# Relative attention: maxima subtracted by GpSimd, full-row products together, bias rows of 256 values

### What does this kernel compute?

```python
def _L0_attn_ref(x, Wqkv, bqkv, Wr, br):
    import math
    import jax, jax.numpy as jnp
    import numpy as np
    HEADS = 16
    REL_WINDOW = 128
    b, s, d = x.shape
    h = HEADS
    hd = d // h
    w = REL_WINDOW
    scale = math.sqrt(d / h)
    qkv = (x @ Wqkv.T + bqkv).reshape(b, s, h, 3 * hd)
    q, k, v = jnp.split(qkv, 3, axis=-1)
    q = q.transpose(0, 2, 1, 3)
    k = k.transpose(0, 2, 1, 3)
    v = v.transpose(0, 2, 1, 3)
    content = jnp.einsum('bhik,bhjk->bhij', q, k) / scale
    idx = jnp.arange(s)
    offsets = jnp.clip(idx[None, :] - idx[:, None], -w, w) + w
    rp = jnp.einsum('bhik,rk->bhir', q, Wr) + br
    pos = jnp.take_along_axis(rp, jnp.broadcast_to(offsets, (b, h, s, s)), axis=-1)
    attn = jax.nn.softmax(content + pos, axis=-1)
    out = jnp.einsum('bhij,bhjk->bhik', attn, v)
    return out.transpose(0, 2, 1, 3).reshape(b, s, d)
```

### Which lines change?

The maxima are subtracted by GpSimd, in SBUF, ahead of the transposes, in place of the split, the turned maxima and the products with -1. The bias product has 256 columns in every tile; the columns behind them, where the distance is clipped, are stored once as zeros, and VectorE adds the last value there with four small operations on a triangle (three tiles of four). ScalarE makes both copies of the bias values; rp has four buffers. TensorE takes both pairs of a kind together, and the transposes last. Stored bias rows are 400 values apart.

```diff
-RW = 511
+RW = 400
...
-    AHEAD, LEAD, BEHIND = 6, 3, 1
+    AHEAD, LEAD, SHIFT, BEHIND = 6, 3, 2, 1
...
-    COLS, WV = 383, HEADS * 16 + 16
+    COLS, WV = 256, HEADS * 16 + 16
 
...
-            pair = (n + 1) // 2
-            return ("m", pair) if 0 <= pair < NS // 2 else None
+            return None
         kind, b = EVEN.get(n % SLOTS), n // SLOTS
         if kind == "t":
             return (kind, (b - 1) * TILES + (n % SLOTS - 6) // 2) if 0 <= b - 1 < NB else None
         return (kind, b + 1) if kind and 0 <= b + 1 < NB else None
 
-    def biases(it):
-
-        return COLS if it < TILES - 1 else 255
+    def fixes(n):
+
+        return n // 4 * 12 + 4 * min(n % 4, 3)
 
...
-        for pair in range(2):
-            for kind, u in (("R", n + AHEAD), ("S", n + LEAD), ("T", n)):
+        for kind, u in (("R", n + AHEAD), ("S", n + LEAD), ("T", n)):
+            for pair in range(2):
                 if live(u):
                     ring[kind, u, pair] = len(ring)
...
-        rp = st.sb("rp", [128, 2, 4, 384])
+        rp = st.sb("rp", [128, 4, 4, COLS])
         pos = st.sb("pos", [128, TILES, 4, T])
         t = st.sb("t", [128, 4, 4, T])
-        mx = st.sb("mx", [128, 2, 2, 4])
-        mr = st.sb("mr", [128, 2, 2, 4])
-        mz = st.sb("mz", [128, 2, 2, 4, 32], BF16)
-        mrow = st.sb("mrow", [128, 2, 2, 128], BF16)
+        mx = st.sb("mx", [128, 4, 4])
...
-                    sp.wait_ge(rel_taken_a, n + 1)
-                    sp.wait_ge(rel_taken_v, n + 1)
+                    sp.wait_ge(rel_taken, 2 * n + 2)
                     if n >= 4:
                         sp.wait_ge(pos_in[it], 16 * (n // 4))
                     else:
-                        sp.wait_ge(cleared, 64)
-                    sp.dma_start(plain_rows(it, 128, biases(it)), rp[:, n % 2, :, 0:biases(it)]).then_inc(rel_stored[it], 16)
+                        sp.wait_ge(cleared, 128)
+                    sp.dma_start(plain_rows(it, 128, COLS), rp[:, n % 4]).then_inc(rel_stored[it], 16)
 
...
-                def row_parts(pair):
-
-                    a = pair % 2
-                    pool.wait_ge(max_done, 8 * pair + 8)
-                    if pair >= 2:
-                        pool.wait_ge(misc_ready, misc_used["m", pair - 2] + 1)
-                    z = [mz[:, a, :, :, j] for j in range(3)]
-                    link(pool.tensor_copy(z[0], mx[:, a]))
-                    link(pool.tensor_tensor(mr[:, a], mx[:, a], z[0], ALU.subtract))
-                    link(pool.tensor_copy(z[1], mr[:, a]))
-                    pool.tensor_tensor(z[2], mr[:, a], z[1], ALU.subtract).then_inc(rows_split, 1)
+                def shift(n):
+
+                    for g in range(4):
+                        pool.wait_ge(max_done, 4 * n + g + 1)
+                        pool.tensor_scalar(t[:, n % 4, g], t[:, n % 4, g], mx[:, n % 4, g:g + 1], None, ALU.subtract
+                                           ).then_inc(shifted, 1)
 
                 for n in range(FIRST, LAST):
                     i, b = n % SLOTS, n // SLOTS + 1
-                    if n % 2 and task(n):
-                        row_parts(task(n)[1])
+                    if live(n + SHIFT):
+                        shift(n + SHIFT)
...
-                    pe.wait_ge(max_done, 4 * n + 2 * pair + 2)
+                    pe.wait_ge(shifted, 4 * n + 2 * pair + 2)
                     for e in range(2):
                         for j in range(TILES):
-                            pe.matmul(ps[:, e, j * 128:(j + 1) * 128], t[:, n % 4, 2 * pair + e, j * 128:(j + 1) * 128],
-                                      ident[:], start=(j == 0), stop=False, is_transpose=True, skip_group_check=True)
-                    if pair == 0:
-                        pe.wait_ge(rows_ready, n // 2 + 1)
-                    for e in range(2):
-                        r = 32 * (2 * pair + e)
-                        ins = pe.matmul(ps[:, e].rearrange("p (j i) -> p j i", j=TILES), minus[r:r + 3],
-                                        mrow[r:r + 3, n // 2 % 2, n % 2].unsqueeze(1).to_broadcast([3, TILES, 128]),
-                                        start=False, stop=True, skip_group_check=True)
+                            ins = pe.transpose(ps[:, e, j * 128:(j + 1) * 128], t[:, n % 4, 2 * pair + e, j * 128:(j + 1) * 128],
+                                               ident[:])
                     ins.then_inc(turned_ready, 1)
 
...
-                    if live(n + AHEAD):
-                        biases_of(n + AHEAD, 0)
-                    if live(n + LEAD):
-                        scores(n + LEAD, 0)
-                    if live(n):
-                        turned(n, 0)
-                    if n % 2 and task(n):
+                    for pair in range(2):
+                        if live(n + AHEAD):
+                            biases_of(n + AHEAD, pair)
+                    for pair in range(2):
+                        if live(n + LEAD):
+                            scores(n + LEAD, pair)
+                    if task(n):
                         misc(n)
                     if live(n - BEHIND):
                         values(n - BEHIND)
-                    if live(n + AHEAD):
-                        biases_of(n + AHEAD, 1)
-                    if live(n + LEAD):
-                        scores(n + LEAD, 1)
-                    if live(n):
-                        turned(n, 1)
-                    if n % 2 == 0 and task(n):
-                        misc(n)
+                    for pair in range(2):
+                        if live(n):
+                            turned(n, pair)
 
...
-                def take_biases(n):
-
-                    c = biases(n % 4)
-                    a_.wait_ge(rel_ready, 2 * n + 1)
-                    if n >= 2:
-                        a_.wait_ge(rel_stored[(n - 2) % 4], 16 * ((n - 2) // 4 + 1))
-                    a_.copy(rp[:, n % 2, 0:2, 0:c], psR[ring["R", n, 0] % RING][:, :, 0:c]).then_inc(rel_taken_a, 1)
+                def take_biases(n, pair):
+
+                    a_.wait_ge(rel_ready, 2 * n + pair + 1)
+                    if n >= 4 and pair == 0:
+                        a_.wait_ge(rel_stored[n % 4], 16 * (n // 4))
+                        a_.wait_ge(far_added, fixes(n - 3))
+                    a_.copy(rp[:, n % 4, 2 * pair:2 * pair + 2], psR[ring["R", n, pair] % RING][:, :, 0:COLS]
+                            ).then_inc(rel_taken, 1)
 
...
-                        take_biases(n + AHEAD)
-                    if live(n):
-                        probabilities(n, 0)
-                    if n % 2 and task(n):
-                        rows(n)
+                        take_biases(n + AHEAD, 0)
+                        take_biases(n + AHEAD, 1)
+                    if task(n):
+                        misc(n)
                     if live(n - BEHIND) and (n - BEHIND) % 4 == 3:
                         gather(n - BEHIND)
                     if live(n):
+                        probabilities(n, 0)
                         probabilities(n, 1)
-                    if n % 2 == 0 and task(n):
-                        misc(n)
 
...
                     if pair == 0:
                         v.wait_ge(pos_in[it], 16 * (n // 4 + 1))
+                        if it < TILES - 1:
+                            for g in range(4):
+                                right = pos[:, it, g, (it + 1) * 128:(it + 2) * 128]
+                                v.scalar_tensor_tensor(out=right, in0=later[:], scalar=rp[:, n % 4, g, COLS - 1:COLS],
+                                                       in1=right, op0=ALU.mult, op1=ALU.add).then_inc(far_added, 1)
                         if n >= 4:
                             v.wait_ge(turned_ready, 2 * (n - 3))
-                            if n % 2 == 0:
-                                v.wait_ge(rows_split, n // 2 - 1)
                     v.wait_ge(scores_ready, 2 * n + pair + 1)
+                    if it < TILES - 1:
+                        v.wait_ge(far_added, fixes(n) + 2 * pair + 2)
                     for e in range(2):
                         g = 2 * pair + e
                         v.tensor_tensor_reduce(out=t[:, n % 4, g], in0=psR[ring["S", n, pair] % RING][:, e], in1=pos[:, it, g],
                                                scale=1.0, scalar=-3e38, op0=ALU.add, op1=ALU.max,
-                                               accum_out=mx[:, n // 2 % 2, n % 2, g:g + 1]).then_inc(max_done, 1)
-
-                def take_biases(n):
-                    c = biases(n % 4)
-                    v.wait_ge(rel_ready, 2 * n + 2)
-                    if n >= 2:
-                        v.wait_ge(rel_stored[(n - 2) % 4], 16 * ((n - 2) // 4 + 1))
-                    v.tensor_copy(rp[:, n % 2, 2:4, 0:c], psR[ring["R", n, 1] % RING][:, :, 0:c]).then_inc(rel_taken_v, 1)
+                                               accum_out=mx[:, n % 4, g:g + 1]).then_inc(max_done, 1)
 
...
-                    if live(n + AHEAD):
```

(43 more changed lines are left out.)

### What did one profiled run look like?

One profiled execution on the slowest core, in us unless ns is written; L12 is line 12 of the kernel. 1 busy time (PEld: TensorE's weight loads), 2 busy tenths in 40 slices (PEclk: granted clock), 3 DMA queues, 4 the chain that ended last, 5 costly groups with the idle time before them and its releaser, 6 DMA issues. The chain is left out here.

```text
span 5141.8 us, 78397 instructions
## 1 busy us (share of the span) xinstructions
PE 3630.8 (71%) x26871; PEld 2271.8 (44%) x26910; DVE 2498.4 (49%) x6284; ACT 1689.8 (33%) x3293; POOL 1745.0 (34%) x2260
## 2 busy tenths in 40 slices
PE   7917999999887586389898486354535572888655
PEld 4904556666567364234343265252235350222234
DVE  4524335555543375544544365633343813777671
ACT  1703334444335121244444121232104110655411
POOL 4852112222158253433332144452026151211114
PEclk9956559988988697589999698667657655999855
DMA  4537558887644204122321302332033342111124
GB/s 146 81 78 213 162 166 244 254 241 223 193 123 51 69 11 132 43 67 53 75 54 39 84 9 90 97 88 65 0 105 63 93 96 81 56 62 60 61 81 96
DMA packets 476660, 515.10 MB, mean 100 GB/s; under 512 B 46166, under 2 KB 434076, under 8 KB 473948
## 3 DMA queue, kind: packets, MB, share of 16 engines
q1 hardware_dynamic: 397724, 432.65, 28.6%
q0 software_dynamic: 75104, 71.31, 7.7%
q10 hardware_dynamic: 3456, 6.29, 0.3%
HBM read 304.19 MB, written 236.21 MB: 105 GB/s over the span
## 5 line engine op out<-in xcount | busy, mean ns | idle before, releaser
L3489 ACT ACTIVATE a_pT<-a_psR 128x1024 f32<-128x1024 f32 x256 | 262.3, 1024 | 525.6 <-PE a_psR L3403 525.6
L3596 DVE CUSTOM_DVE_ANT_0 a_t<-a_psR,a_pos 128x512 f32<-128x512 f32 x512 | 332.3, 687 | 211.0 <-PE a_psR L3374 79.3
L1704 DVE TENSOR_REDUCE a_mx<-a_psR 128x2 f32<-128x1024 f32 x256 | 301.0, 1219 | 99.9 <-PE a_psR L1543 88.4
L3397 PE MATMUL a_psR<-a_ident,a_t 128*128 128x128 f32 x2048 | 339.2, 319 | 7.2 <-ACT a_pT L3489 6.0
L1635 ACT ACTIVATE a_pT<-a_psR 128x1024 f32<-128x1024 f32 x256 | 261.1, 1025 | 220.8 <-PE a_psR L1561 217.5
L3397 PEld LDWEIGHTS a_psR<-a_ident,a_t 128*128 128x128 f32 x2048 | 267.4, 162 | 102.0 <-issue 59.4
L3289 POOL CAST a_mz<-a_mx 128x8 bf16<-128x8 f32 x64 | 13.9, 218 | 755.1 <-DVE a_mx L3596 686.0
L4373 POOL DMA_INDIRECT X<-m_ys,m_xi x156 | 244.8, 1570 | 56.0 <-issue 44.6
L3605 DVE COPY a_rp<-a_psR 128x766 f32<-128x766 f32 (+1 forms) x128 | 113.7, 889 | 285.9 <-PE a_psR L3358 277.3
L1230 DVE TENSOR_REDUCE a_mx<-a_psR 128x1 f32<-128x512 f32 (+1 forms) x256 | 147.4, 618 | 169.2 <-PE a_psR L1012 168.6
L938 POOL TENSOR_SCALAR_AFFINE_SELECT a_pT<-a_pT 128x256 f32<-128x256 f32 (+1 forms) x192 | 104.4, 544 | 336.4 <-ACT a_pT L1117 330.6
(11 more groups left out here) (560 smaller groups left out, 9299.3 us busy)
## 6 DMA issues: line engine op xcount, KB each, us to landing
PR<-a_rp SPq DMA_DIRECT2D x96, 766.0 KB, 5.5
a_pos<-PR SPq DMA_DIRECT2D x64, 768.0 KB, 6.7
a_pos<-PR SPq DMA_DIRECT2D x64, 512.0 KB, 6.2
a_spreadi<-INV SPq DMA_DIRECT2D x32, 512.0 KB, 8.0
PR<-a_rp SPq DMA_DIRECT2D x32, 510.0 KB, 5.1
XS<-in_XS_fill_dram SPq DMA_DIRECT2D x6, 2574.0 KB, 13.4
m_xs<-XS SPq DMA_DIRECT2D x24, 528.0 KB, 5.5
r_wgu<-in_L_wgu_dram SPq DMA_DIRECT2D x64, 192.0 KB, 2.4
```

The costliest lines, as they stand in the source:

```text
L1704: v.tensor_reduce(mx[:, u // 4 % 2, u % 4, 2 * pair:2 * pair + 2], psR[x % RING][:], AX.X, ALU.max, negate=True).then_inc(max_done, 1)
L3397: pe.matmul(ps[:, e, j * 128:(j + 1) * 128], t[:, n % 4, 2 * pair + e, j * 128:(j + 1) * 128], ident[:], start=(j == 0), stop=False, is_tr ...
L3489: a_.activation(pT[:, n % PTB, 2 * pair:2 * pair + 2], psR[ring["T", n, pair] % RING][:], ACT.Exp).then_inc(exp_done, 1)
L3596: v.tensor_tensor_reduce(out=t[:, n % 4, g], in0=psR[ring["S", n, pair] % RING][:, e], in1=pos[:, it, g], scale=1.0, scalar=-3e38, op0=ALU ...
```

### What were the times without the change?

| | |
|---|---|
| time, median of 3 runs | 5035.83 us (5035.33 to 5109.89) |
| span of the profiled execution | 5141.8 us |
| PE busy | 3630.8 us, 71% |
| DVE busy | 2498.4 us, 49% |
| ACT busy | 1689.8 us, 33% |
| POOL busy | 1745.0 us, 34% |
| mean granted TensorE clock | 0.779 |
| the stage of the change, about | 400 to 1390 us of the span |

### Did it help?

Slower: a run takes 1.4% more time than it did.

| | before | after |
|---|---|---|
| time, median | 5048.98 us of 4 runs (5035.33 to 5109.89) | 5127.74 us of 4 runs (5122.83 to 5131.99) |
| ratio to before | 1 | 1.0143, 95% interval 1.0097 to 1.0189 |
| span of the profiled execution | 5141.8 us | 5121.2 us |
| stage, first exponential to last output addition | 963.8 us | 944.3 us |
| GpSimd busy in the whole program | 1745.0 us | 2487.1 us |

The kernel became 1.4% slower, where 2.2% faster was forecast. The two profiled executions stand the other way round from the times, because the one of before took 106 us more than the 5035.83 us that were its median before the prediction; so the lengths of the two traces are not to be compared, but what waits for what is.

What follows compares the result with a forecast made beforehand. TensorE was taken to bound the relative attention, busy 892.06 of 920 us; 155 us gross saved less 45 us for the exponential wait gave 110 us off, 4925 us predicted, range 4865 to 5020.

Steps and rivals of the forecast that it cites:

- GpSimd's subtraction, priced from its casts: GpSimd in the relative attention: 0.54 us per subtraction, four per row, 2.2 us of under 7.
- What comes off TensorE: Subtracting products 0.64 us, bias products 0.25, small maxima products about 0.1: 1.0 us a row at full clock.
- The narrower bias rows alone: TensorE's bias products, 256 columns for 383: 0.17 us a step to an estimated 0.11, saving 0.25 us a row.
- The wait behind the second exponential: TensorE's next scores wait for the second exponential in the three-buffer ring: 0.4 us lost per row, some 45 us.
- The clock: TensorE in the relative attention: mean granted clock 0.81, at which the 1.0 us saved a row becomes 1.2.
- the gross 155 us: TensorE's saving before losses: 1.2 us a row at clock 0.81, times 128 rows.
- the 7.6 us a row: Pace of the relative attention before the change, set by TensorE: 128 rows in some 920 us.
- Named as the other side: Queued bias rows or GpSimd's use of the shared memory port eat the gain: about 5050 us; no separate chance given.
- faster work would queue the transfers: Transfers, already busy 0.74 of the stage, queue the bias rows at a faster pace, so VectorE waits for them.
- GpSimd would stretch VectorE's 687 ns pass: GpSimd on the shared memory port lengthens VectorE's pass and eats the gain, giving about 5050 us.

### Why was the prediction wrong?

**The outcome and its cause.** The kernel became 1.4% slower because GpSimd became the engine that sets the pace of the stage: 512 subtractions of 1.58 us on the mean are 800 of its 944 us, and GpSimd was busy for 909 of 920 us, where it had been busy for 189. With the subtraction cut to a quarter of its columns the program took 4895 us instead of 5128; with the same full subtraction in a two-input form of 1.04 us, 4956; with it on VectorE, 4944. The other way round, the kernel before, given four idle subtractions a row on GpSimd, went from 5079 to 5311 us.

**The step that failed: GpSimd's subtraction, priced from its casts.** The prediction took 0.54 us an operation, four a row, 2.2 of under 7 us, and so saw no limit there. It measured 1.56 us (median), nearly three times as much: 6.3 us a row, 7.4 with the splits and transfer starts that GpSimd has beside it. The trace of the kernel before held more on this than the casts (512 values in each):

```profile
L938 POOL TENSOR_SCALAR_AFFINE_SELECT a_pT<-a_pT 128x512 f32<-128x512 f32 x64 | 45.6, 712 | 66.4 <-ACT a_pT L1117 65.6
...
L1972 POOL TENSOR_TENSOR a_h<-a_zn,a_gb 128x512 f32<-128x512 f32 x16 | 28.8, 1801 | 1.3
...
L3261 POOL TENSOR_TENSOR a_rest<-a_whole,a_parts 128x512 f32<-128x512 f32 x16 | 18.5, 1154 | 1.3
...
L3260 POOL CAST a_parts<-a_whole 128x512 bf16<-128x512 f32 x16 | 9.8, 616 | 14.8 <-ACT a_whole L3515 9.1 <-DMA SPREAD_rB<-a_parts 5.7
```

The operations with one input took 0.62 us (the cast) and 0.71 (the selection), those with two inputs 1.15 to 1.80 on the mean. A cast reads one input and writes one output, as the subtraction does, but it is another form, and the true price could not be read there. A range up to 1.80 could have been set. Its low end from the two-input operations already makes 4.6 us a row, 5.7 with the other work, and at any price above some 1.4 us GpSimd passes the 6.6 us a row that TensorE is estimated to need in the 5036 us runs. The Trainium skill, in GPSIMD Engine Reference (§4.1, Engine selection), calls one-input work on this engine "roughly line-rate", and §3.1 of that page has 512 elements in 769 ns as its best case. This case's cast and selection lie under that; the subtraction with a per-partition scalar, 1.56 us, takes twice as long, and the measurement decides.

**What comes off TensorE: right in kind.** The removed products and narrower bias rows were put at 1.0 us a row at full clock. With the whole subtraction moved to VectorE a row took 5.9 us, and with GpSimd doing a quarter of it 5.5; the prediction's own terms, 6.6 less 1.0 plus 0.4, give 6.0. With VectorE subtracting and the other parts of the change as they are, the program took 4944 us, 88 us under the quickest run of the kernel before beside it, where 110 were forecast. Nothing of it reached the time of the changed kernel, because TensorE was no longer the limit: it was busy for 740 of 920 us. The narrower bias rows alone, priced at 0.25 us of the 1.0, gained nothing when put into the kernel before by themselves (ratio 1.002, 0.998 to 1.006), and why stays open.

**The wait behind the second exponential: there, but no loss against the old order.** It was put at 0.4 us a row, some 45 us in all (0.4 times 128 is 51). With a quarter of the subtraction left to GpSimd, TensorE's scores waited 48.7 us for that exponential. But this was counted as pure loss against the old order, and the old order has waits of its own: with a quarter of the subtraction, it took 31 us more, not less.

**The clock.** The sum was worked out at the clock of the traced execution, 0.81 in the stage, and that execution took 106 us more than the median. In the traces of all eight kernels the program outside the stage took 4177 to 4196 us (span less stage), so nearly all that separates these executions lies in the stage; in the 5036 us runs it took an estimated 850 us (5036 less that rest), 6.6 us a row. Against such runs the gross 155 us was probably too high (1.0 us times 128 is 128 at full clock), and the 7.6 us a row hid how near GpSimd would come. The kernel before took 5032 to 5206 us in its 24 runs, the changed one 5123 to 5132 in four. That fits a stage that GpSimd paces and TensorE's clock does not, but it proves nothing: the kernel with the subtraction on VectorE scattered as little, 4943 to 4946 us.

**Named as the other side, and not what happened.** That faster work would queue the transfers: their share fell from 0.74 to 0.63, and with a quarter of the subtraction it was far higher (0.88 over 600 us) while the kernel was the fastest of all. VectorE did sit idle for the bias rows for longer, 154 us over the whole stage against 54 before, but it was busy for only 475 of 920 us; with the subtraction moved to VectorE, and the same transfers, this wait was 53 us and the program 184 us faster. That GpSimd would stretch VectorE's 687 ns pass: it took 686.

### What carries over to other kernels?

When work moves to an engine that seems idle, price it by an operation of the same form on that engine, or by the dearest near one in the trace; a cast does not price an arithmetic operation with a per-partition scalar. Then add the engine's whole load per unit of work and hold it against the pace wanted, here 6.3 + 1.1 us a row against 6.6: an engine that was 20% busy became the bottleneck. And look whether the traced execution is typical of the times before taking its clock and its pace for the sum.

### What did the runs show of the hardware?

GpSimd's subtraction of a per-partition scalar costs 1557 ns for 512 values and 606 for 128 (medians), by these two an estimated 2.5 ns a value and 0.3 us fixed; subtracting a broadcast second input costs 1043 ns, a third less, though it has one input more. VectorE does the scalar form in 481 ns (median).

How far GpSimd disturbs VectorE depends on the kind of VectorE's operation. Its pass with one input in PSUM took 682 to 687 ns on the mean in every run, whatever GpSimd did. Its additions with both inputs in SBUF did not keep their time: the output addition took 292 ns before, 494 on the mean beside GpSimd's scalar form and 919 beside the two-input form. The Trainium skill, in SBUF — State Buffer ("Who interferes with whom"), says that VectorE with two SBUF inputs contends with a GpSimd instruction that reads SBUF, and with at most one, outside its two-port modes, does not; these figures agree. The scalar subtraction on VectorE, 466 ns at least, reached 1389 at most; what made the long ones long stays open.

The granted clock in the stage did not follow TensorE's busy share alone. Over 460 to 1060 us, which lies within the stage of every kernel, it was 0.78 at 97% busy in the kernel before, 1.00 at 92% with a quarter of the subtraction, and 0.82 at 80% in the changed kernel. Nor did it follow GpSimd's load alone: with the two-input form GpSimd was busy for 529 of those 600 us, and the clock was 0.94. What sets it stays open.
